# Unit 8 of the expert selection moves from ScalarE and GpSimd to VectorE

## The edit

Unit 8 leaves the list of masked units. ScalarE's `below(1)`, `above_of(8)` and `sign_of(8)` go, and so does GpSimd's `masked(8)`. VectorE gets `select(8)` ahead of `select(10)`, and TensorE takes unit 8 ahead of unit 10. GpSimd still makes the scores of unit 8 (`pairs(8)`).

```diff
-MASKED = (0, 1, 8)
+MASKED = (0, 1)
...
-SELECTS = tuple((u, 0) for u in (2, 3, 4, 5, 6, 7, 13, 14, 10, 11, 9)) + LAST_HALVES
-SUM_ORDER = ((2, 3, 4, 5, 6, 7, 0, 1), (13, 14, 10, 8, 11, 9, 12, 15))
+SELECTS = tuple((u, 0) for u in (2, 3, 4, 5, 6, 7, 13, 14, 8, 10, 11, 9)) + LAST_HALVES
+SUM_ORDER = ((2, 3, 4, 5, 6, 7, 0, 1), (13, 14, 8, 10, 11, 9, 12, 15))
...
             masked(0)
             masked(1)
             pairs(12)
-            masked(8)
...
             project_out(0)
+            sum_head(8)
             sum_head(10)
-            sum_head(8)
             sum_head(11)
...
             read_pairs(15)
-            below(1)
-            above_of(8)
-            sign_of(8)
...
             weigh(0, 0)
+            select(8)
             select(10)
             select(11)
             select(9)
```

## The program it belongs to

```python
def _L1_ffn_ref(x, norm_w, wq, keys, expert_down, expert_up):
    # HEADS = 8, K = 16, NUM_KEYS = 32
    inv = jax.lax.rsqrt(jnp.mean(x * x, axis=-1, keepdims=True) + EPS)
    x_norm = x * inv * norm_w
    q = (x_norm @ wq).reshape(B, T, HEADS, 2, DIM_KEY)
    sim = jnp.einsum('bthpd,hkpd->pbthk', q, keys)
    s1, i1 = jax.lax.top_k(sim[0], K)
    s2, i2 = jax.lax.top_k(sim[1], K)
    all_idx = ...      # all pairs of i1 and i2
    all_scores = ...   # all sums of s1 and s2
    final_scores, pk = jax.lax.top_k(all_scores, K)
    final_idx = jnp.take_along_axis(all_idx, pk, axis=-1)
    wd = expert_down[final_idx]
    wu = expert_up[final_idx]
    hidden = jnp.einsum('btd,bthkd->bthk', x_norm, wd)
    hidden = jax.nn.gelu(hidden, approximate=False)
    hidden = hidden * jax.nn.relu(final_scores)
    return jnp.einsum('bthk,bthkd->btd', hidden, wu)
```

## The kernel as it stood

| | us |
|---|---|
| median of 3 runs | 79.36 (79.18 to 80.7) |
| the profiled execution, own time | 79.59 |
| its span, slowest core (all: 77.2 to 78.1) | 78.1 |
| TensorE matmul busy | 66.1 (85%) |
| VectorE busy | 61.2 (78%) |
| ScalarE busy | 45.4 (58%) |
| GpSimd busy | 34.6 (44%) |

### Its profile

One profiled execution on the slowest core, in us unless ns is written; L12 is line 12 of the kernel. 1 busy time (PEld: TensorE's weight loads), 2 busy tenths in 40 slices (PEclk: granted clock), 3 DMA queues, 4 the chain that ended last, 5 costly groups with the idle time before them and its releaser, 6 DMA issues.

```text
span 78.1 us, 1962 instructions; the slowest of 8 cores (77.2 to 78.1 us)
## 1 busy us (share of the span) xinstructions
PE 66.1 (85%) x531; PEld 54.0 (69%) x531; DVE 61.2 (78%) x278; ACT 45.4 (58%) x83; POOL 34.6 (44%) x49
## 2 busy tenths in 40 slices
PE   1989867999997998989699899899999399399970
PEld 1977746997695885567578394549669299299760
DVE  1463358888987887574899979999999899999930
ACT  0706307699778825646699979959999990000000
POOL 4535400042000003204298999999799969200000
PEclk9999999999999999999999999999999999999999
DMA  0777998993000000000000000000000000000011
GB/s 0 211 182 177 235 185 245 334 283 105 5 4 0 0 8 0 0 0 4 0 0 0 13 0 4 0 0 0 0 0 0 0 8 0 4 0 0 3 30 34
DMA packets 5408, 4.05 MB, mean 52 GB/s; under 512 B 277, under 2 KB 5014, under 8 KB 5398
## 3 DMA queue, kind: packets, MB, share of 16 engines
q1 hardware_dynamic: 5110, 3.80, 18.3%
q10 hardware_dynamic: 288, 0.13, 0.6%
HBM read 3.80 MB, written 0.13 MB: 50 GB/s over the span
## 4 chain that ended last, share of the span: by engine, by line
PE 34%; DVE 17%; issue 12%; ACT 11%; DMA 10%; POOL 8%; SPq 2%; DVEq 1%; ACTq 0%; POOLq 0%
DMA ffn_in<-in_L_ffn_w_up 10%; DVE weight L1382 8%; PE work L701 7%; POOL weight L393 5%; ACT weight L795 3%; PE ring L715 3%; POOL weight L377 2%; PE work L510 2%; DVE top L1318 2%; ACT sim_hm L795 2%; DVE tail L1327 2%; PE summed L479 2%; PE ring L525 2%; ACT sim L795 2%; ACT splitT L795 1%
## 5 line engine op out<-in xcount | busy, mean ns | idle before, releaser
L377 POOL TENSOR_TENSOR weight<-sim 128x1024 f32<-128x1024 f32 x7 | 13.2, 1913 | 0.0
L328 POOL TENSOR_TENSOR rstd<-var_eps,mhalf 128x1 f32<-128x1 f32 x4 | 2.3, 572 | 16.5 <-DVE var_eps L1090 12.8
L701 PE MATMUL summed<-ident,weight 128*128 128x128 f32 x64 | 7.9, 274 | 1.3 <-POOL weight L393 1.3
L701 PE MATMUL work<-ident,weight 128*128 128x128 f32 x64 | 7.5, 274 | 1.3 <-DVE weight L1382 1.3
L701 PEld LDWEIGHTS summed<-ident,weight 128*128 128x128 f32 x64 | 7.1, 141 | 2.1 <-issue 1.6
L1382 DVE SCALAR_TENSOR_TENSOR weight<-weight,theta 128x512 f32<-128x512 f32 (+1 forms) x7 | 8.4, 1271 | 0.0
L701 PEld LDWEIGHTS work<-ident,weight 128*128 128x128 f32 x64 | 7.0, 141 | 1.7 <-issue 1.7
L393 POOL TENSOR_TENSOR weight<-weight,mask 128x1024 f32<-128x1024 f32 x3 | 7.1, 2367 | 0.7 <-ACT mask L1001 0.7
L423 PE MATMUL summed<-warm_in 128*128 128x128 bf16 x63 | 6.0, 257 | 1.6 <-DVE warm_in L1046 1.6
L423 PEld LDWEIGHTS summed<-warm_in 128*128 128x128 bf16 x63 | 5.3, 120 | 1.9 <-issue 1.6
L1382 DVE SCALAR_TENSOR_TENSOR weight<-ring,theta,weight 128x1024 f32<-128x1024 f32 x5 | 6.3, 1280 | 0.3 <-ACT weight L795 0.2
(11 more groups left out here) (228 smaller groups left out, 171.1 us busy)
## 6 DMA issues: line engine op xcount, KB each, us to landing
wq_in<-in_L_ffn_wq SPq DMA_DIRECT2D x2, 512.0 KB, 8.7
down_in<-in_L_ffn_expert_down SPq DMA_DIRECT2D x1, 512.0 KB, 11.2
up<-in_L_ffn_expert_up SPq DMA_DIRECT2D x1, 512.0 KB, 11.6
ffn_in<-in_L_ffn_w_gate SPq DMA_DIRECT2D x1, 256.0 KB, 5.3
ffn_in<-in_L_ffn_w_up SPq DMA_DIRECT2D x1, 256.0 KB, 7.6
ffn_in<-in_L_ffn_w_down SPq DMA_DIRECT2D x1, 256.0 KB, 6.2
keys_in<-in_L_ffn_keys SPq DMA_DIRECT2D x1, 256.0 KB, 6.5
xin<-in_x SPq DMA_DIRECT2D x1, 128.0 KB, 2.8
```

Of the source, the lines that this page charges most:

```text
L328: tt(rstd[:, t:t + 1], var_eps[:, t:t + 1], mhalf[:, t:t + 1], ALU.pow).then_inc(rstd_ready, 1)
L377: tt(weight[:, u, :].rearrange("p (i j) -> p i j", j=NK), half[:, 0, :].unsqueeze(2).broadcast_to([P, NK, NK]), half[:, 1, :].unsqueeze(1) ...
L701: last = mm(sums[t][:, c, :], weight[:, u, c * P:(c + 1) * P], ident[:], start=(at == 0 and c % 4 == 0), stop=(at == HEADS - 1 and c % 4 = ...
```

## A guess before measuring

The prediction took VectorE's selects behind the first projection to bound the end: their chain 1.27 + 1.19 + 5.04 = 7.50 us instead of 8.43, the end moving by 1.0, so 79.36 - 1.0 = 78.4 us, range 77.9 to 79.1.

## Timing with the edit

Change in run time: -1.1%.

| | before | after |
|---|---|---|
| median, us | 79.41 (79.18 to 80.7, 6 runs) | 78.57 (78.23 to 79.67, 6 runs) |
| ratio to before, 95% interval | | 0.9885 [0.9862, 0.9907] |
| span of the profiled execution, slowest core, us | 78.1 | 77.1 |
| VectorE busy, us | 61.2 | 60.5 |
| ScalarE busy, us | 45.4 | 43.2 |

The kernel is faster by about 0.9 us (0.7 to 1.1 by the interval), inside the range of the prediction. VectorE got one more select and yet its busy time fell by 0.7 us.

The account below looks back on a forecast made before the run.

Parts of the forecast that it names:

- Step 1: Behind the first projection: unit 10's select, 3.39 us, is held back by GpSimd's masked multiplication for some 2.1 us.
- Step 2: VectorE's last selects: with one more and no hold, 7.50 us instead of 8.43, ending at about 71.98, 0.93 earlier.
- Step 3: TensorE behind the first projection: idle 1.29 us until the first select ends, then 48 transposes, 5.67 us, without a break.
- Step 4: Kernel end: weighing 0.93 us earlier, last projection near 72.65 instead of 73.65, end moved 1.0 us to 78.4.
- Step 5: Strongest way to miss: first SBUF select takes 3.39 us whatever GpSimd does; later steps move 1.19 us, to about 80.5.
- Step 6: Other engines: what ScalarE and GpSimd lose otherwise lies off the path; no size given.

## Looking back

### Why the prediction was right

**The main cause.** In the kernel before, GpSimd's masked multiplication of unit 8 held back VectorE's select of unit 10 (a select sets a unit's scores below the threshold to zero): the select took 3.39 us instead of 1.28, because both instructions read two operands from SBUF and VectorE, which had started 0.04 us later, had to wait until GpSimd was done. The change took that multiplication away and gave VectorE one select more. The measured balance: with the multiplication alone left out (unit 8 then enters the sum with none of its scores set to zero), the last stage (from the first select behind tile 0's weighing to the last write of the output tile) fell from 11.65 to 9.78 us; with the additional select in its place it is 10.74. So the hold cost the stage 1.87 us, the additional select costs it 0.96, and 0.91 us is left, which is the gain of the whole kernel within its interval (79.41 to 78.57 us, ratio 0.9885 [0.9862, 0.9907], so 0.7 to 1.1 us). VectorE's row of selects changed by more, 2.11 us down (8.43 to 6.32) and 1.19 up (to 7.51): with the multiplication alone left out TensorE becomes the later engine, and some 0.24 us of what VectorE saves is not used.

**Step 1, the reading of the long select as a hold by GpSimd.** Right. With a multiplication of the same size put back on spare data, one select took 3.33 us again, the last stage grew by 2.04 us over the changed kernel, and the kernel took 80.59 us. With half the columns (1.26 us of GpSimd instead of 2.35) the longest select took 2.24 us. In all three cases it ended 1.07 to 1.08 us after GpSimd. A GpSimd fill of 1.80 us at the same moment, which reads nothing, left every select at 1.28 us or less. Every core shows the same in each of these kernels. And in the trace before, a select with one operand in PSUM ran under a GpSimd multiplication at 1.28 us.

**Step 2, the length of VectorE's last row of selects: 7.50 us instead of 8.43.** Right; it measured 7.51 us. The additional select cost its 1.19 us net there too: seven selects without the multiplication took 6.32 us, and eight took 7.51.

**Step 3, TensorE, in the kernel before, running the 48 transposes of the last six units "without a break into the last projection".** Wrong, without harm to the sum. The row of 48 transposes, 5.67 us, hid a pause. TensorE's weight loads of the kernel before show it:

```profile
67.99 4.80 PEld L701 LDWEIGHTS work<-ident,weight 128*128 128x128 f32 x44 [1.45 <-issue]
...
73.03 0.42 PEld L701 LDWEIGHTS work<-ident,weight 128*128 128x128 f32 x4 [0.24 <-issue]
...
73.62 1.86 PEld L715 LDWEIGHTS ring<-up,gw 128*128 128x128 f32 x16 [0.17 <-issue]
```

The last four transposes waited for the last half select, which ended at 64.48 + 8.43 = 72.91, 0.12 us before their weight load. TensorE had already caught up with VectorE before the end, and VectorE's queue set the end before as it does after. Where TensorE was not made to wait, the 48 transposes took 5.40 us. That is why the early start brought nothing by itself: after the change TensorE loads the first of these weights 1.98 us after the first select's start (66.36 - 64.38) instead of 3.51 (67.99 - 64.48), 1.53 us sooner, and then pauses three times, for 0.34, 0.24 and 0.24 us. The profile names no releaser for these pauses; by the times it is VectorE, as the last of them ends 0.12 us after the last select (64.38 + 7.51 = 71.89, then 72.01). The prediction's two sums, one for each engine, gave 72.4 and 72.6 us for the end of the transposes, and it went by the later one, VectorE's, so the slip cost nothing. It did cost in an expectation: for the kernel without the multiplication, where TensorE does set the end, 1.2 us of gain were expected and 1.87 measured. There the transposes took 5.40 us instead of the 5.67 of the row with the pause, began 2.09 us after the first select instead of 2.25, and the projection was recorded 0.16 us before their modelled end.

**Step 4, the end moving by 1.0 us.** It moved by 0.91, so the mechanism held and the size was a little off. The prediction moved the weighing (VectorE's multiplication of tile 1's sum by the hidden values) forward by 0.93 us, as the end of the selects, but the last projection behind it by 1.00 (73.65 to 72.65), with no reason for the difference. Measured from the first select, the weighing came 0.93 us earlier (8.62 to 7.69) and the projection 0.91 (9.17 to 8.26). The prediction also put 0.15 + 0.47 = 0.62 us between the end of the last select and the modelled end of the transposes; it is 0.78 before (72.91 to 73.69) and after (71.89 to 72.67).

**Step 5, the way to miss.** It was that the 3.39 us belong to the first select from SBUF whatever GpSimd does, at 80.5 us. The changed kernel's first such select took 1.28 us at most, so this fell with the result, and the multiplication put back on spare data brought the long select back.

**Step 6, ScalarE's and GpSimd's savings off the path.** Right for ScalarE: with its mask operations put back and only a fill on GpSimd, the stage was as long as in the changed kernel, 74.91 - 64.18 = 10.73 us. For GpSimd the time it saved counted only through the hold.

### What to carry to other kernels

Before work is moved from a busy engine to GpSimd, look at what VectorE does in the same stretch: in these runs an operation of two SBUF operands stood still behind a GpSimd multiplication of two SBUF operands that had started first, and a multiplication of 2.36 us that spared VectorE 1.19 us of selects cost it 2.11 us. A select with one operand in PSUM, and selects beside a GpSimd fill, which only writes, went through unharmed. Whether the same multiplication would have paid at a moment when VectorE reads from PSUM was not tried. A mean over a group hides such a case; the maximum of a group, set beside what another engine did at that time, finds it, and a merged row's length is no pure cost until the weight-load rows show that it has no pause.

### What the runs showed of the hardware

- The hold was one-sided and lasted as long as GpSimd's operation. GpSimd's multiplications took 2.35 to 2.36 us with the select waiting, and 4.70 us for two with no such select at hand (the masks of units 0 and 1). In each case GpSimd's instruction had started first, by 0.04 to 0.11 us over all cores; what happens when VectorE is first was not tried.
- The held select finishes 1.07 to 1.09 us after GpSimd over all cores, 0.2 us less than the 1.28 it takes alone, behind a multiplication of 512 columns (1.26 us) as behind one of 1024 (2.36 us). Either a part of it is done before the wait, or GpSimd lets go before its recorded end; no run here tells which.
- A float32 transpose of 128 x 128 with its weight load costs TensorE 0.11 us in a row of 48 without a wait (5.28 / 48), at a granted clock of 1.00 in that stretch, the upper of its two levels (2.4 GHz).
